# Another order of the work behind an LSTM loop: the last state, a tile's norm, and the last tiles of a feed-forward layer

## The diff under test

Only the order of calls in the lists of the engines changes, and `down` can now do a part of its four blocks, so that the last tile's `down(7, 0)` is split around `turn_hqb(7)`. The hunks are, in order, those of GpSimd, ScalarE (two), VectorE (two) and TensorE (two).

```diff
--- before.py
+++ after.py
@@ -582,8 +582,8 @@
             inner_scaled(4)
             inner_unit(6)
             inner_scaled(5)
+            inner_unit(7)
             inner_scaled(6)
-            inner_unit(7)
             inner_scaled(7)
 
         @block.scalar
@@ -885,14 +885,14 @@
                     gelu((t - 3) // 2)
                     exp_back()
 
-            last_norm(6)
             lstm_act(1, T)
+            lstm_tanh(1, T)
             keep_xq(5)
-            lstm_tanh(1, T)
             gate_of(0)
             keep_state1(T - 1)
+            last_norm(6)
+            gelu(7)
             row_magnitudes(6)
-            gelu(7)
             inner_magnitudes(0)
             gate_of(1)
             gate_of(2)
@@ -923,8 +923,8 @@
             inner_magnitudes(6)
             keep_hqa(5)
             keep_hqb(5)
+            inner_magnitudes(7)
             keep_hqa(6)
-            inner_magnitudes(7)
             keep_hqb(6)
             keep_hqa(7)
             keep_hqb(7)
@@ -1366,16 +1366,16 @@
                 if t >= 5 and t % 2:
                     rows_unit((t - 5) // 2)
                     rows_round((t - 5) // 2)
+            lstm_pre(1, T)
             skip_stats(6)
             gained(6)
+            lstm_cell(1, T)
             final_rows(6)
-            lstm_pre(1, T)
             last_scale(6)
+            inner_product(0)
             rows_unit(6)
-            lstm_cell(1, T)
-            inner_product(0)
+            inner_scales(0)
             rows_round(6)
-            inner_scales(0)
             inner_round(0)
             inner_product(1)
             inner_scales(1)
@@ -1405,9 +1405,9 @@
             residual(3)
             inner_round(5)
             inner_product(7)
+            inner_scales(7)
+            residual(4)
             inner_round(6)
-            residual(4)
-            inner_scales(7)
             residual(5)
             inner_round(7)
             residual(6)
@@ -1734,9 +1734,9 @@
                     ins = e.transpose(ps[0:w, 7 - j % 2, (ic - 4) * P:(ic - 3) * P], ff[:, j % 3, ic * P:ic * P + w], ident[:])
                 ins.then_inc(hqb_turned, 1)
 
-            def down(j, part):
+            def down(j, part, first=0, last=4):
                 e.wait_ge((hqa_ready, hqb_ready)[part], j + 1)
-                for ic in ((0, 1, 2, 3), (4, 5))[part]:
+                for ic in (range(first, last), (4, 5))[part]:
                     w = min(P, INNER - ic * P)
                     ins = e.matmul(ps[:, 6 + j % 2, D:2 * D], hqt[j % 2][0:w, ic], wd_t[0:w, ic],
                                    start=(ic == 0), stop=(ic == IC - 1))
@@ -1818,14 +1818,15 @@
             turn_hqa(5)
             turn_hqb(5)
             down(5, 0)
+            down(5, 1)
             turn_hqa(6)
-            down(5, 1)
+            turn_hqb(6)
             down(6, 0)
-            turn_hqb(6)
+            turn_hqa(7)
             down(6, 1)
-            turn_hqa(7)
+            down(7, 0, 0, 2)
             turn_hqb(7)
-            down(7, 0)
+            down(7, 0, 2, 4)
             down(7, 1)
```

## What the kernel has to compute

```python
# second layer, attention's place: x is [64, 16, 256]
for each step t, for each layer l:
    gates = x @ w_ih.T + h @ w_hh.T + bias
    i, f, g, o = exp(i), exp(f), tanh(g), sigmoid(o)
    c = f * c + i * g
    h = o * tanh(c)
x = gelu(lstm_out @ proj_w.T + proj_b) + input_seq
out = layernorm(x) * ln_g + ln_b          # added to h, then normed again
# second layer, feed-forward
q(x): scale = max(|block of 16|) / 6; round x / scale to the FP4 grid; times scale
h = silu(q(x) @ q(w_gate).T) * (q(x) @ q(w_up).T)
return h_before + q(h) @ q(w_down).T
```

## Where the time went without the edit

| | before |
|---|---|
| time, median of 3 runs | 498.23 us (496.53 to 499.24) |
| profiled execution, own time | 498.66 us |
| its span | 496.9 us |
| PE busy | 456.1 us (92%) |
| DVE (VectorE) busy | 381.1 us (77%) |
| ACT (ScalarE) busy | 184.5 us (37%) |
| POOL (GpSimd) busy | 200.2 us (40%) |
| chain that ended last | PE 41%, DVE 20%, ACT 4%, POOL 3%, issue 3% of the span |

### One profiled run, no edit

One profiled execution on the slowest core, in us unless ns is written; L12 is line 12 of the kernel. 1 busy time (PEld: TensorE's weight loads), 2 busy tenths in 40 slices (PEclk: granted clock), 3 DMA queues, 4 the chain that ended last, 5 costly groups with the idle time before them and its releaser, 6 DMA issues.

```text
span 496.9 us, 5628 instructions
## 1 busy us (share of the span) xinstructions
PE 456.1 (92%) x1946; PEld 294.4 (59%) x1946; DVE 381.1 (77%) x692; ACT 184.5 (37%) x382; POOL 200.2 (40%) x196
## 2 busy tenths in 40 slices
PE   4899999999969999989896799999998999699997
PEld 3778888888854455768673323333323333488774
DVE  2479999879898896754695886788888876767882
ACT  1132433321632302235210145466465556434432
POOL 1355555538325131286711332323424512156541
PEclk9999999999999999789797989999999999799999
DMA  8999998842078000001000000000000000000000
GB/s 315 425 420 423 419 424 344 319 184 90 0 302 381 1 2 0 0 1 42 0 1 1 0 0 2 1 1 1 1 1 2 0 0 2 0 1 11 13 32 32
DMA packets 8139, 52.08 MB, mean 105 GB/s; under 512 B 936, under 2 KB 1968, under 8 KB 2992
## 3 DMA queue, kind: packets, MB, share of 16 engines
q1 hardware_dynamic: 8112, 51.74, 25.8%
HBM read 50.69 MB, written 1.05 MB: 104 GB/s over the span
## 4 chain that ended last, share of the span: by engine, by line
PE 41%; DVE 20%; ACT 4%; POOL 3%; issue 3%; DVEq 0%; ACTq 0%; POOLq 0%
PE ps L1426 11%; PE ps L1522 8%; PE ps L1626 8%; PE ps L1708 6%; PE ps L1741 4%; DVE pooled L1188 2%; DVE pooled L1186 2%; DVE attw L1181 2%; ACT pooled L728 1%; DVE hrow L1196 1%; DVE cst L1190 1%; DVE arena L1080 1%; DVE bst L946 1%; POOL rs L398 1%; POOL xn L479 1%
## 5 line engine op out<-in xcount | busy, mean ns | idle before, releaser
L1462 PE MATMUL ps<-arena 128*128 128x256 f32 x512 | 113.9, 384 | 9.3 <-DMA arena<-in_x 9.3
L1462 PEld LDWEIGHTS ps<-arena 128*128 128x128 f32 x512 | 98.0, 192 | 24.2 <-DMA arena<-in_x 10.8
L406 POOL TENSOR_TENSOR arena<-arena,pooled 128x2048 f32<-128x2048 f32 x16 | 58.9, 3682 | 64.5 <-DVE pooled L1013 64.5
L634 ACT ACTIVATE arena<-arena 128x2048 f32<-128x2048 f32 x16 | 30.6, 1911 | 84.1 <-POOL arena L406 84.1
L1626 PE MATMUL ps<-arena,h0T 128*64 128x512 f32 x248 | 59.3, 600 | 0.6 <-ACT h0T L733 0.6
L1008 DVE TENSOR_REDUCE pooled<-arena 128x128 f32<-128x2048 f32 x16 | 36.4, 2276 | 19.1 <-DMA arena<-in_xg 19.1
L1522 PE MATMUL ps<-high,x_high_low 128*128 128x512 f32 x128 | 41.5, 437 | 1.8 <-ACT x_high_low L684 1.0
L1426 PE MATMUL ps<-xtp,arena 128*128 128x512 f32 x96 | 41.8, 593 | 0.8 <-ACT xtp L612 0.8
L397 POOL TENSOR_SCALAR rs<-mv 128x1 f32<-128x1 f32 (+2 forms) x25 | 6.9, 278 | 86.8 <-DVE mv L950 86.8
L1011 DVE TENSOR_REDUCE pooled<-arena 128x128 f32<-128x2048 f32 x16 | 36.4, 2275 | 4.1 <-PE ps L1426 4.1
L1626 PE MATMUL ps<-arena 128*64 128x512 f32 x128 | 34.3, 660 | 3.9 <-issue 3.9
(11 more groups left out here) (170 smaller groups left out, 757.0 us busy)
## 6 DMA issues: line engine op xcount, KB each, us to landing
arena<-in_xg SPq DMA_DIRECT2D x16, 1024.0 KB, 15.7
arena<-in_x SPq DMA_DIRECT2D x15, 1024.0 KB, 13.8
arena<-in_lstm_w SPq DMA_DIRECT2D x1, 4096.0 KB, 22.8
arena<-in_convw SPq DMA_DIRECT2D x3, 1024.0 KB, 16.9
arena<-in_experts SPq DMA_DIRECT2D x1, 2048.0 KB, 9.3
arena<-in_w_gu SPq DMA_DIRECT2D x1, 1408.0 KB, 11.5
params<-in_params SPq DMA_DIRECT2D x1, 1038.0 KB, 26.1
arena<-in_convw SPq DMA_DIRECT2D x2, 512.0 KB, 6.0
```

The costliest lines, as they stand in the source:

```text
L406: pool.tensor_tensor(xg[n % XG], xg[n % XG], bc(mean[:, c % 2, cc * CR + r0:cc * CR + r0 + P].unsqueeze(2), [P, P, BS]), ALU.subtract).the ...
L634: e.activation(xg[n % XG], xg[n % XG], ACT.Square).then_inc(sq_ready, 1)
L1462: ins = e.matmul(ps[:, 2 * (c % 2) + o, 0:CR], convw[:, k, cc, o * P:(o + 1) * P], xin[:, k // 4, k % 4, cc], start=(k == 0 and cc == 0), ...
```

## A guess before measuring

TensorE bounds the kernel behind the loop. An earlier start of 3.8 us and 2.5 us of clock make 6.3; less 1.2 and 1.5, plus 0.7, gives 4.3 us: 498.2 becomes 493.9 us, range 491.3 to 496.8 us.

## Timing with the edit

Run time went down by 0.87%.

The changed kernel took 493.73 us (median of 12 runs, 490.88 to 496.12) beside 498.25 us for the kernel before (median of 12 runs, 494.89 to 500.48). The ratio is 0.9913, with a 95% interval of 0.9883 to 0.9942: faster by 4.5 us.

The account below looks back on a forecast made before the run.

Parts of the forecast that it names:

- The projection of the last tile: Behind the loop: with layer 1's state earlier, the projection starts near 427.6 and not 431.36 us, 3.8 us gained.
- The clock: Behind the loop: without long idle it stays at 2.4 GHz; projection 1.4 for 2.8 us, 48 matmuls 10.3 for 11.39: 2.5 us.
- PE was to wait 1.2 us for `inner_product(1)`: Ahead of gate_up(3, 0): inner_product(1) stands behind inner_round(0), whose chain comes only 2.3 to 3 us earlier; 1.2 us lost.
- A further 1.5 us: Later places where VectorE moves less than PE: 1.5 us more taken off the gain.
- The last tiles' order: At the end: shorter waits, with down(6, 1) and half of down(7, 0) filling former waits; 0.7 us gained.
- `turn_hqb(5)` came 0.7 us earlier, as said: At the end: turn_hqb(5) no longer waits 1.03 us behind inner_round(6).
- just meets its data: Last tiles: turn_hqa(6) just meets its data although inner_round(6) comes 1.8 us later.
- the delay of `inner_round(6)`: Last tiles: inner_round(6) comes 1.8 us later, while the last tile's scales come 2 us earlier.
- The prediction's way to the slower side: Later sixth tile idles PE several microseconds at two places, clock falls to 1.2 GHz, 500.5 us; chance of slower 0.04.

## Afterwards

### Why the prediction was right, and where terms of it were wrong

The prediction was 493.9 us, 4.3 us less than before; measured were 493.73 us, 4.5 us less. It named the bound rightly: TensorE (PE) idled 3.95 us behind the loop for layer 1's last state, because VectorE took the sixth tile's norm first, and then it worked for some 50 us without a pause, so that whatever is gained ahead of that stretch lasts to the end. This is the main cause of the measured gain: with the new order directly behind the loop alone, and the last tiles as before, the kernel took 494.47 us, and the part of the trace from PE's first call behind the loop to the end (the stage) was 4.6 us shorter, of 4.8 us for the whole change.

The terms, one by one, counted in the stage:

- The projection of the last tile was to start 3.8 us earlier. It started 9.19 us behind the stage's beginning and not 12.97: 3.78 us. The prediction rests on PE's products for layer 1's last state ending near 422.3 us in the kernel before, which this row shows (420.42 + 1.89 us):

```profile
420.42 1.89 PE L1626 MATMUL ps<-arena,pooled 128*64 128x512 f32 x8
```

- The clock was to stay at 2.4 GHz and give 2.5 us. It did stay (granted clock 1.00 for 0.50 in 431 to 436 us), and with three useless matmuls put into the wait of the kernel before, and no result any earlier, the stage was 2.1 us shorter. In the changed kernel the projection and the 48 matmuls behind it, up to the end of `gate_up(3, 0)`, ended 4.54 us earlier; with the wait of 1.34 us added and the 3.78 us taken off, 2.1 us are the clock's. The 2.5 us were 0.4 us too much: the projection took 1.56 us and not 1.4, and the 48 matmuls 10.5 us, the wait left out, and not 10.3.
- PE was to wait 1.2 us for `inner_product(1)`. It waited 1.34 us. With `rows_round(6)` put back ahead of `inner_scales(0)` it waited 2.79 us, so the wait does hang on that chain, through `inner_unit(0)`, `inner_magnitudes(0)` and `gate_of(1)`.
- A further 1.5 us were set aside for later places where VectorE would move less than PE. Here the sum failed: nothing was lost. `gate_up(3, 0)` ended 4.54 us earlier, and `gate_up(7, 1)`, 32 us on, still 4.51 us earlier. PE had no wait between them. VectorE did move less at first: counted in the stage, `inner_product(1)` came 2.88 us earlier. But the next one, `inner_product(2)`, already came 4.25 us earlier, and the last, `inner_product(7)`, 4.50 us. In the kernel before, VectorE had idled 1.29 us ahead of `inner_product(2)`, for `gate_of(2)`, which waits for PE's results; in the changed kernel it did not idle there:

```profile
443.81 0.89 DVE L1259 TENSOR_TENSOR arena<-arena,ps 128x704 f32<-128x704 f32 x1 [1.29 <-ACT arena L793]
```

```profile
441.69 0.83 DVE L1259 TENSOR_TENSOR arena<-arena,ps 128x704 f32<-128x704 f32 x1
...
444.83 2.80 PE L1708 MATMUL ps<-gu_parts,xq_parts 128*128 128x512 f32 x12
```

The second row after is PE's `gate_up(4, 0)`, which needs that product: it was ready at 442.52 us, 2.3 us before PE came to it. So no wait of PE ended with VectorE in this stretch, and the 1.5 us had no place in the sum.

- The last tiles' order was to give 0.7 us. From `gate_up(7, 1)` to the end it gave 0.3 us (4.51 us became 4.8). `turn_hqb(5)` came 0.7 us earlier, as said. But `turn_hqa(6)`, which "just meets its data", waited 0.92 us. What was mis-sized is the delay of `inner_round(6)`, taken at 1.8 us. Counted in the stage it ended 1.88 us earlier than before, where the work ahead of it came 4.51 us earlier: 2.6 us of delay. The exchanged calls account for 1.75 us of it, as predicted: `inner_round(6)` began 0.93 us behind the start of `inner_product(7)` before and 2.68 us after. VectorE and GpSimd show where the rest comes from. First the first of the two instructions of `inner_round(6)` in the kernel before, then both in the changed kernel, then `inner_unit(7)` on GpSimd there:

```profile
479.69 1.16 DVE L1234 SCALAR_TENSOR_TENSOR arena<-arena 128x704 f32<-128x704 bf16 x1
```

```profile
479.07 2.02 DVE L1234 SCALAR_TENSOR_TENSOR arena<-arena 128x704 f32<-128x704 bf16 x1
481.13 0.89 DVE L1235 SCALAR_TENSOR_TENSOR arena<-arena 128x704 f32<-128x704 bf16 x1
```

```profile
478.96 1.39 POOL L483 TENSOR_TENSOR arena<-arena 128x704 f32<-128x704 f32 x1 [1.24 <-DVE arena L1268]
```

In the changed kernel the first instruction started 0.11 us behind `inner_unit(7)` on GpSimd and ended 0.74 us behind its end; without GpSimd beside it, its twin takes 0.89 us. That is 1.13 us, where the kernel before lost 0.27 us in the same way (1.16 us): the 0.86 us between them are nearly the whole wait of 0.92 us. The Trainium skill says on the page "SBUF — State Buffer", section "Who interferes with whom", that a VectorE instruction with two SBUF inputs contends with a GpSimd instruction that reads SBUF, that the port pair they share is an exclusive lock, and that the order of issue decides who waits; the 2.02 us beside 0.89 us agree, but for the 0.15 us by which the instruction ended sooner than a full 0.89 us behind GpSimd's.

The errors, 1.5 us too much given back later, 0.4 us each too much hoped from the clock and the last tiles, and 0.1 us too little for the new wait, ran against each other, so that the total is off by 0.5 us in the stage, less than its largest part. Put right they read 3.8 + 2.1 - 1.3 - 0.0 + 0.3 = 4.9, which is the 4.8 us of the two profiles but for rounding. That the 4.3 us forecast lie so near the 4.5 us of the medians is in part luck: the measured ratio leaves 2.9 to 5.8 us open, and the terms can be judged only in the traces.

The prediction's way to the slower side was that PE would idle at two places and its clock fall again. With the change as a whole this did not happen in either profile. It is no idle thought all the same: with the rounding ahead of the scales the clock fell behind 2.79 us of idle, and the kernel took 496.42 us. With the new order of the last tiles alone it fell behind waits of 0.92 and 0.47 us, and the kernel took 499.83 us, more than before (ratio 1.0039, 1.0014 to 1.0064). Why the same two waits left the clock up in the changed kernel is open.

### What to carry to other kernels

Price a wait of TensorE twice: the wait itself, and the matmuls behind it at half the clock if it falls; here 3.8 us of start and 2.1 us of clock, of which 1.3 us went into a new wait. When an order list is changed, look at which chain the next buffer release hangs on: two calls of VectorE in the other order (the sixth tile's rounding ahead of the first block scales) were worth 3.0 us of the stage, half of it wait and half clock. An engine that waits for TensorE's results moves up with TensorE; do not count a loss behind it without naming the wait that would end last.

### What the runs showed of the hardware

- The granted clock fell behind 3.95 us and behind 2.79 us of PE idle, and did not fall behind 1.34 us. Waits of 0.92 and 0.47 us, with 0.9 us of work between them, were followed by a fall in one profile out of four. In each fall the granted clock reached 0.50, that is 1.2 GHz: twelve matmuls of 512 columns took 4.36 for 2.82 us, eight of 256 columns 3.43 for 1.99 us. The Trainium skill, page "TensorE: Matmul & The Clock Gate", Part 1, tells of two rates, 1.2 and 2.4 GHz, chosen by how busy PE has been of late; these numbers agree.
- Useless matmuls in a wait paid here: three of them made the kernel before faster by 0.5% (0.16 to 0.84%) and its stage 2.1 us shorter, though they produced nothing. In the kernel with only the new order of the last tiles, one such matmul in the wait of 0.92 us made the stage 1.5 us shorter.
- A VectorE instruction of 0.89 us took 2.02 us when it began 0.11 us behind a GpSimd instruction of 1.39 us. With a start 0.98 us behind such an instruction it took 1.16 us.
